# Two-row-half projections, new engine orders and fixed PSUM banks in the per-batch step of a transformer block

**Trace summary.** How to read it: one execution, slowest core, us unless ns; L and a number is a source line. 1 busy time by engine, 2 the same in 40 slices (tenths; PEclk the granted TensorE clock), 3 DMA queues, 4 the chain that set the end, 5 groups by cost and what they waited for, 6 DMA issues and landing times.

```text
span 250.8 us, 5202 instructions
## 1 busy us (share of the span) xinstructions
PE 225.2 (90%) x1561; PEld 179.2 (71%) x1561; DVE 180.1 (72%) x639; ACT 110.6 (44%) x312; POOL 116.2 (46%) x139
## 2 busy tenths in 40 slices
PE   0689999999999999999999999888789999999930
PEld 0434767787977977868968879775389999997510
DVE  2734388989999999999988889886526656655430
ACT  2035453545436247147246272550056766665410
POOL 1322244344133267266353486847106676757460
PEclk9998699999999999999999999999999999999995
DMA  6999999999800002002011394223585676664210
GB/s 145 308 329 359 350 246 354 348 334 295 277 2 3 1 34 96 0 33 97 0 64 66 110 309 170 91 100 128 169 236 148 184 204 172 205 205 124 68 30 13
DMA packets 30973, 40.16 MB, mean 160 GB/s; under 512 B 3929, under 2 KB 26080, under 8 KB 30936
## 3 DMA queue, kind: packets, MB, share of 16 engines
q1 hardware_dynamic: 27704, 31.31, 43.1%
q0 software_dynamic: 3232, 8.41, 9.3%
HBM read 24.80 MB, written 16.22 MB: 164 GB/s over the span
## 4 chain that ended last, share of the span: by engine, by line
PE 58%; DVE 11%; issue 11%; DMA 6%; POOL 4%; SPq 4%; ACT 3%; ACTq 0%; POOLq 0%; DVEq 0%
PE bank L743 12%; PE bank L832 8%; PE bank L786 7%; PE bank L764 6%; PE bank L852 5%; POOL out L677 4%; DMA out<-tok 3%; PE bank L773 3%; PE bank L750 3%; SPq L547 3%; PE bank L804 2%; PE bank L704 2%; DMA w_gu<-in_L_wmod 1%; PE bank L794 1%; DMA tok<-sorted_rows 1%
## 5 line engine op out<-in xcount | busy, mean ns | idle before, releaser
L677 POOL DMA_INDIRECT out<-tok x37 | 36.5, 988 | 31.1 <-DVE tok L1682 19.7
L614 POOL TENSOR_TENSOR arena<-arena 128x512 f32<-128x512 f32 x16 | 20.3, 1267 | 46.7 <-issue 36.9
L628 POOL DMA_INDIRECT sorted_rows<-tok,pos_all x32 | 32.0, 1002 | 11.3 <-issue 8.1
L743 PE MATMUL bank<-arena,late 128*128 128x512 f32 x64 | 35.5, 664 | 1.2 <-ACT arena L1098 0.9
L1017 PE MATMUL bank<-tok,w_gu 128*128 128x128 f32 x256 | 33.9, 276 | 0.9 <-ACT tok L1304 0.9
L832 PE MATMUL bank<-late 128*128 128x256 f32 x128 | 32.7, 380 | 0.0
L1017 PEld LDWEIGHTS bank<-tok,w_gu 128*128 128x128 f32 x256 | 31.1, 192 | 1.3 <-ACT tok L1304 0.8
L1671 DVE TENSOR_TENSOR tok<-tok,bank 128x256 f32<-128x256 f32 x37 | 15.6, 421 | 22.9 <-PE bank L1049 11.6
L1413 DVE TENSOR_TENSOR arena<-bank,tab 128x512 f32<-128x512 f32 x32 | 21.7, 678 | 7.2 <-PE bank L743 7.1
L786 PEld LDWEIGHTS bank<-arena 128*128 128x128 f32 x160 | 21.3, 191 | 7.2 <-issue 6.5
L764 PE MATMUL bank<-arena 128*128 128x128 f32 (+3 forms) x64 | 23.7, 456 | 0.3 <-ACT arena L1109 0.3
(11 more groups left out here) (166 smaller groups left out, 438.6 us busy)
## 6 DMA issues: line engine op xcount, KB each, us to landing
sorted_rows<-w_gu SPq DMA_DIRECT2D x1, 6352.5 KB, 24.9
tok<-sorted_rows SPq DMA_DIRECT2D x32, 192.5 KB, 3.2
w_gu<-in_L_ffn_routed_gate_w SPq DMA_DIRECT2D x4, 1024.0 KB, 13.2
w_gu<-in_L_ffn_routed_up_w SPq DMA_DIRECT2D x4, 1024.0 KB, 11.8
tok<-in_L_attn_x SPq DMA_DIRECT2D x8, 256.0 KB, 5.3
sorted_rows<-sorted_rows SPq DMA_DIRECT2D x20, 48.1 KB
tok<-sorted_rows SPq DMA_DIRECT2D x20, 48.1 KB
out<-tok POOLq DMA_INDIRECT x37
```

What stands on the lines that cost most here:

```text
L614: nc.gpsimd.tensor_tensor(qkt[:, b.k % 2, m], rope_parts[:, 2 * m], rope_parts[:, 2 * m + 1], ALU.add).then_inc(rot_done, 1)
L628: nc.gpsimd.indirect_dma_start(out=sorted_rows, out_offset=bass.IndirectOffsetOnAxis(ap=pos_all[:, b.k, j:j + 1], axis=0), in_=tok[:, b.k, ...
L677: nc.gpsimd.indirect_dma_start(out=out_rows, out_offset=bass.IndirectOffsetOnAxis(ap=rows_in[:, o.k % RING, C_NUM:C_NUM + 1].bitcast(I32), ...
L743: nc.tensor.matmul(to[:, :], w_qk[:, n], ht[:, b.k % 2], start=True, stop=True).then_inc(full, 1)
```

**Old kernel.**

| | before |
|---|---|
| median of 3 runs | 251.62 us (251.06 to 252.21) |
| the profiled execution | 252.57 us, span 250.8 us |
| mean granted TensorE clock | 0.975 of full speed |
| TensorE matmul (PE) | 225.2 us busy, 90% |
| TensorE weight load (PEld) | 179.2 us, 71% |
| VectorE (DVE) | 180.1 us, 72% |
| ScalarE (ACT) | 110.6 us, 44% |
| GpSimd (POOL) | 116.2 us, 46% |
| chain that ended last | PE 58%, DVE 11%, issue 11%, DMA 6%, POOL 4% |

**Task.**

```python
mod = (silu(c) @ wmod).reshape(8, 6, 1, 128)      # sa, ca, ga, sb, cb, gb; ga and gb kept at |.| >= 0.25
h = layernorm(x) * (1 + ca) + sa
# attention: feature = d * 16 + head; a head's outputs come from that head's inputs only
xh = h.reshape(B, T, 8, 16)
q = rope(einsum('btqh,qdh->btdh', xh, w_q).reshape(B, T, 128))   # k likewise; v without rope
# rope pairs feature 2i with 2i+1: r1 = x1 cos - x2 sin, r2 = x1 sin + x2 cos
x = x + ga * softmax(causal(q k^T / sqrt(128))) @ v
h = layernorm(x) * (1 + cb) + sb
shared = (silu(h @ sg) * (h @ su)) @ sd           # inner width 256
logits = h @ gate_w; id = argmax(logits); xs = h * sigmoid(max(logits))
routed = (silu(xs @ rg[id]) * (xs @ ru[id])) @ rd[id]
out = x + gb * (shared + routed)
```

**Modification.** The step is rewritten. The pair (even, odd) structure of the projections is used: queries come as q0 (what the even inputs give, in two copies) and q1 (the odd inputs), each a contraction over 64 rows, on different rows of the array, and written to different banks; keys likewise. The tables of cosines and sines, the weights and the norm's output are laid out for this. Every use of a PSUM bank has a fixed bank. The shared expert's down weights are multiplied by the gate on GpSimd for every batch, so that VectorE's multiply of its output goes. The score is made on ScalarE from a tanh. The one-hot reads and writes the logits' bank. The first norm's statistics of batches 2 to 7, before one in each step, stand in the steps 0 to 3. The orders of all engines' work in a step are new, and the head-mixing weights are loaded by two queues.

```diff
+def step_uses(b):
+    return [
+        ("p2", b - 1, 1), ("p3", b - 1, 2), ("s0", b - 2, 3), ("down", b - 3, 1), ("n1", b + 1, 2), ("pv", b, 1),
+        ("p0", b, 0), ("q0", b + 1, 2), ("q1", b + 1, 3), ("k0", b + 1, 0), ("k1", b + 1, 1), ("s1", b - 2, 2),
+        ("h2", b - 2, 3), ("p1", b, 0), ("n2", b - 1, 1), ("s2", b - 2, 2), ("s3", b - 2, 0)]
...
             def project(b, n):
                 if n == 0:
                     read_out("n1", b)
-                to, full = product_bank(f"p{n}", b)
-                nc.tensor.matmul(to[:, :], w_qk[:, n], ht[:, b.k % 2], start=True, stop=True).then_inc(full, 1)
+                banks = [bank_for(PROJECTED[2 * n + m], b) for m in range(2)]
+                for part in range(2):
+                    cols = slice(part * T // 2, (part + 1) * T // 2)
+                    for m, (to, full) in enumerate(banks):
+                        rows = slice(m * HALF, (m + 1) * HALF)
+                        last = nc.tensor.matmul(to[:, cols], w_qk[rows, n], ht[rows, b.k % 2, cols], start=True, stop=True)
+                        if part:
+                            last.then_inc(full, 1)
...
             def step(b):                                   # TensorE
...
                 if in_range(b, NB):
-                    project(b, 3)
+                    scores(b, 0)
                 if in_range(b + -1, NB):
                     values(b + -1, 2)
                     values(b + -1, 3)
                 if in_range(b, NB):
-                    project_values(b)
+                    scores(b, 1)
+                if in_range(b + -2, NB):
+                    shared_up(b + -2, 0)
                 if in_range(b + -3, NB):
                     shared_down(b + -3)
+                if in_range(b + -2, NB):
+                    rank(b + -2)
                 if in_range(b + 1, NB):
                     normed_t(b + 1)
...
+                    scores(b, 2)
+                    project_values(b)
+                    probs_turned(b, 0)
                 if in_range(b + 1, NB):
                     project(b + 1, 0)
                     project(b + 1, 1)
...
+            def gate_down(b, dest):                        # GpSimd
+                if b.k == 0:
+                    pool.wait_ge(s_shared_w, 48)
+                    pool.wait_ge(rows_out_done, NB // 2)
+                elif b.k < GATED:
+                    bk, before = place_of("down", b + -1)
+                    pool.wait_ge(b_full[bk], before + 1)
+                nc.gpsimd.tensor_tensor(dest.rearrange("p (c n) -> p c n", c=FC), w_sd[:, :, :],
+                                        tok[:, b.k, 0:1, C_GATE:C_GATE + D].broadcast_to([P, FC, D]), ALU.mult
+                                        ).then_inc(sd_gated, 1)
...
-            def sigmoid_exp(b):                            # ScalarE
+            def score_of(b):
                 act.wait_ge(top_done, b.count(1, 1))
-                nc.scalar.activation(top_exp[:, b.k % 2], top_logit[:, b.k % 2], ACT.Exp, scale=-1.0).then_inc(sig_exp, 1)
+                nc.scalar.activation(top_exp[:, b.k % 2], top_logit[:, b.k % 2], ACT.Tanh, scale=0.5).then_inc(sig_tanh, 1)
+                act.wait_ge(sig_tanh, b.count(1, 1))
+                nc.scalar.activation(score[:, b.k % 2], top_exp[:, b.k % 2], ACT.Identity, bias=half_col[:, :], scale=0.5
+                                     ).then_inc(score_done, 1)
...
-            def score_of(b):                               # VectorE
-                dve.wait_ge(sig_exp, b.count(1, 1))
-                V.tensor_scalar(top_den[:, :], top_exp[:, b.k % 2], 1.0, None, ALU.add).then_inc(g_step, 1)
-                dve.wait_ge(g_step, b.count(1, G_STEPS + 1))
-                V.reciprocal(score[:, b.k % 2], top_den[:, :]).then_inc(score_done, 1)
...
-            def shared_out(b):
-                bk, before = product_of("down", b)
-                dve.wait_ge(q_full[bk], before + 1)
-                shared = BQ[bk][:, :].rearrange("p (j d) -> p j d", j=TILES)
-                V.tensor_tensor(shared, shared, tok[:, b.k, :, C_GATE:C_GATE + D], ALU.mult).then_inc(gated, 1)
-                dve.wait_ge(gated, b.count(1, 1))
-                base = tok[:, b.k, :, C_BASE:C_BASE + D]
-                V.tensor_tensor(base, base, shared, ALU.add).then_inc(q_out[bk], 1)
...
             def step(b):                                   # VectorE
-                if in_range(b, NB):
-                    rope_part(b, 0)
                 if in_range(b + -2, NB):
                     normalise(b + -2, 1)
                 if in_range(b + -1, NB):
                     row_max(b + -1, 2)
                 if in_range(b, NB):
-                    rope_part(b, 1)
+                    for n in range(len(PROJECTED)):
+                        rope_part(b, n)
...
+                if b.k == 2:
+                    statistics(At(5), 0)
+                if in_range(b, NB):
+                    row_max(b, 0)
+                if b.k == 0:
+                    statistics(At(2), 0)
                 if in_range(b + -2, NB):
                     choose(b + -2)
...
+                if b.k in (1, 2, 3):
+                    statistics(At({1: 4, 2: 6, 3: 7}[b.k]), 0)
...
                 if in_range(b + -3, NB):
-                    shared_out(b + -3)
+                    gated_out(b + -3, "down", 0, TILES)
...
-                if in_range(b + 2, NB):
+                if b.k == -1:
                     statistics(b + 2, 0)
+                if b.k == 0:
+                    statistics(At(3), 0)
```

More of the change, by code:

```diff
@@ L102 @@
 HALVED = LAST - 1
[L103 to L119, removed]
@@ L121 @@
-DRAIN_USES = [
[L122 to L126, removed]
+GATED = HALVED
+LAYER_NORMS = {norm: n for n, norm in enumerate(
+    (kind, k) for b in range(FIRST_STEP, NB + 1) for kind, k in ((0, b + 2), (1, b)) if 0 <= k < NB)}
@@ L128, with places @@
+USED_BANKS = 7
+def places():
+    made = [use for b in range(FIRST_STEP, NB) for use in step_uses(b) if 0 <= use[1] < NB] + DRAIN_USES
+    used, place = [0] * USED_BANKS, {}
+    for kind, k, bank in made:
+        place[kind, k] = bank, used[bank]
+        used[bank] += 1
+    return place, used
+PLACES, USES_OF_BANK = places()
 SORT_STEPS = 3 + (E.bit_length() - 1) + 19
 EXPERT_STEPS = 4
[L132 to L140, removed]
@@ L143, in product_of, with place_of @@
[L143 to L155, removed]
+def place_of(kind, b):
+    return PLACES[kind, b.k]
+HALF = D // 2
+PROJECTED = ("q0", "q1", "k0", "k1")
@@ L158, in block_program, with halves @@
+def halves(ap):
+    return ap.rearrange("p (i two) -> p two i", two=2)
 def block_program(nc, x, w_q, w_k, w_v, gate_w, sg_w, su_w, sd_w, rg_w, ru_w, rd_w, c, wmod, table, sel, out):
@@ L477, in _ @@
             sp.dma_start(tok[:, 0, :, C_BASE:C_BASE + D], x_tok[:, 0]).then_inc(s_x[0], 16)
[L479 to L483, removed]
+            load_weight_rows(sp, 0)
+            rows_2i = table.rearrange("(i two) n -> two i n", two=2)
+            sp.dma_start(tab[:, 0:C_HEAD], table[:, 0:C_HEAD]).then_inc(s_table, 16)
+            sp.dma_start(tab[:, C_HEAD:C_COS], rows_2i[:, :, C_HEAD:C_COS]).then_inc(s_table, 16)
             sp.dma_start(sel_sb[:, :, :], sel).then_inc(s_sel, 16)
-            sp.dma_start(tab[:, C_COS:], table[:, C_COS:]).then_inc(s_angles, 16)
+            sp.dma_start(tab[0:HALF, C_COS:C_REV], rows_2i[0, :, C_COS:C_REV]).then_inc(s_angles, 16)
+            sp.dma_start(tab[HALF:P, C_COS:C_SIN], rows_2i[1, :, C_SIN:C_REV]).then_inc(s_angles, 16)
+            sp.dma_start(tab[HALF:P, C_SIN:C_REV], rows_2i[1, :, C_COS:C_SIN]).then_inc(s_angles, 16)
+            sp.dma_start(tab[:, C_REV:], table[:, C_REV:]).then_inc(s_angles, 16)
             sp.dma_start(w_router[:, :], gate_w).then_inc(s_router, 16)
@@ L587, in rstd_of @@
             def rstd_of(b, n):
-                pool.wait_ge(aggr_done, layer_norm_turn(b, n))
-                nc.gpsimd.tensor_scalar(var_eps[:, n], mean_var[:, n, :, 1], EPS, None, ALU.add).then_inc(eps_done, 1)
+                pool.wait_ge(aggr_done[n], b.count(1, 1))
+                if n == 0 and b.k > 0:
+                    pool.wait_ge(norm1_done, b.count(1, 0))
+                nc.gpsimd.tensor_scalar(var_eps[:, n], mean_var_of(b, n)[:, :, 1], EPS, None, ALU.add).then_inc(eps_done, 1)
                 pool.wait_ge(eps_done, layer_norm_turn(b, n))
@@ L632, in step @@
             def step(b):
+                if in_range(b + 2, NB):
+                    rstd_of(b + 2, 0)
                 if in_range(b + -4, NB):
                     scatter(b + -4, 0)
-                if in_range(b + 2, NB):
-                    rstd_of(b + 2, 0)
+                if in_range(b + -2, GATED):
+                    gate_down(b + -2, w_sd_now[:, :])
+                if in_range(b + 1, NB):
+                    value_weights(b + 1)
                 if in_range(b + -4, NB):
@@ L800, in route @@
                 read_out("n2", b)
-                pe.wait_ge(rank_step, b.count(5, -2) if b.k else 1)
```

(67 more changed lines are left out.)

306 lines of the change are left out of this document (141 added, 165 removed).

**Forecast.** The prediction took TensorE to bound the steps, VectorE close behind. Overlapping projection halves would save at most 14 us over eight batches, three quarters kept, about 10.5 us, with drain, sort and experts unchanged: 241 us, range 233 to 251 us.

**After the run.** New time over old: 1.008, so slower.

| | before | after |
|---|---|---|
| median of 20 runs | 252.19 us (248.78 to 253.32) | 253.08 us (251.29 to 254.84) |
| ratio after / before | | 1.008 (95% interval 1.0048 to 1.0111) |
| profiled execution, span | 252.57 us, 250.8 us | 251.29 us, 249.0 us |
| mean granted clock | 0.975 | 0.959 |
| TensorE matmul busy | 225.2 us | 217.0 us |

The changed kernel is slower, by 0.35% in the medians of all 20 runs and by 0.8% in the ratio. The ratio counts fast executions alone, and by that some of the slower ones of the kernel before drop out. The changed kernel's profiled execution is the fastest of its 20 runs, so spans of the two profiles are not compared here; steps within them are.

What follows compares the result with a forecast made beforehand.

Steps and rivals of the forecast that it cites:

- Four passes of 512 columns become eight halves that overlap: In the projections: twice as many passes of half the columns, row halves running at the same time, under 3.5 us a batch.
- 1.77 us from each of eight like steps, three quarters of it kept: In TensorE's chain: overlapping row halves save 1.77 us a step, at most 14 us over eight batches, about 10.5 us kept.
- the 17.9 us that the sum went by: Length of a full step before the change, nearly all of it a chain of matmuls on TensorE.
- the 10.5 us that were counted on: Forecast saving of the whole kernel: three quarters of 14 us, the rest left to waits of a new order.
- VectorE falls from 17 to about 15 us a step: In each step VectorE loses the gate's multiply, later four statistics with aggregation, and two score operations: about 2 us.
- 16.1 had been forecast: TensorE's new time in a step, in us, with VectorE's some 15 us below it, both near their limits.
- The new order adds some waits: In the steps: both engines stand near their limits, so waits leave three quarters of the 14 us.
- The strongest way to the other side: Row halves run one after the other, new order with fixed banks adds about 0.4 us a step: 255 us; slower 0.14.

**Why the prediction missed: the idle time of one early step, and a VectorE that shrank by less than was counted.**

The prediction was 241 us, 233 to 251 us, with 0.80 for faster; the kernel took 253.08 us against 252.19, 0.8% slower by the ratio.

**The main cause of the outcome.** In the step from batch 0 to batch 1 TensorE stood idle for 1.69 us until VectorE had done its rotations, and then its granted clock fell to half for some 7 us. With 11 transposes that nothing reads put into that place, the clock stayed full there and the kernel took 250.66 us, ratio 0.9945 (0.9907 to 0.9984) where the changed kernel has 1.008 (1.0048 to 1.0111). That is 2.4 us by the medians and 3.4 us by the ratios, either way more than the measured loss (0.9 and 2.0 us). Of it, 1.75 us show in that step of the two profiles. So the clock made a small gain into a small loss; most of the way from 241 to 253 us has other causes, which follow.

**Four passes of 512 columns become eight halves that overlap: right.** A batch's projections went from 3.5 us to 1.93 us. The Trainium skill, page "TensorE: Matmul & The Clock Gate", section "Why this matters for your kernels", says that matmuls with a small contraction run concurrently when each lies in a row group of its own. By that, the trace agrees: 0.12 us for a pass of 256 columns, against 0.22 us for half of a 512-column pass.

**1.77 us from each of eight like steps, three quarters of it kept: the term that was mis-sized.** At 1.3 us a step, the four late steps should have gained 5.3 us; they gained 3.35 us. The two early steps should have gained 2.6 us; they lost 3.37 us. They are not like the others: the kernel before did them in 12.60 and 16.13 us, not in the 17.9 us that the sum went by. Keeping TensorE busy gave 1.79 us of that loss back. With the projections put back to full contractions inside the new order, the four late steps were 3.41 us longer than in the changed kernel, and the kernel took 256.18 us, ratio 1.0149. Set against the kernel whose TensorE was kept busy, full contractions cost 1.0149 minus 0.9945, 2.0% or about 5 us, and the six steps of the two profiles differ by 4.0 us. By this estimate the halves are worth 4 to 5 us here, not the 10.5 us that were counted on.

**VectorE falls from 17 to about 15 us a step: a third of it came.** From the start of one batch's last values to the next, VectorE was busy for 17.04 us in the kernel before, and for 16.09 us (batch 2 to 3) and 16.80 us (4 to 5) in the changed one. Over the four late steps it went from 67.34 to 64.45 us, 0.7 us a step in place of 2. The gate's multiply went, but other operations became longer. The first norm's operation reads and writes with a stride, 385 ns at the least where 334 was the least before. And operations met GpSimd's work: in the steps where GpSimd had both scatters and rotations to do, a 128x4 tensor_scalar took 1.47 and 2.00 us where it took 0.17 us in the two steps before them, without scatters. With its operand in PSUM, it took 0.17 us beside the same work, two steps fell from 16.97 and 17.48 to 16.57 and 16.58 us, and the kernel (kept busy as well) took 248.93 us, ratio 0.9883. In those two steps VectorE was busy for 15.2 us, as forecast, and TensorE all the time, 16.6 us where 16.1 had been forecast. I had counted operations taken away, each at its old duration, and had not asked what the new order would run beside them. The Trainium skill, page "SBUF — State Buffer", section "Who interferes with whom", says that VectorE and GpSimd share a port pair, that tensor_scalar between SBUF operands can need it, and that the one that comes second blocks until the first is done. The trace agrees on the wait, since the stretched operation ended together with GpSimd's rotation, but not on the order: the operation is recorded from 116.22 us on and that rotation from 116.90 us.

**The new order adds some waits: right in kind, wrong in weight.** I had let waits cost their own length, 0.4 us a step in the worst case. The wait of 1.69 us cost more than itself through the clock that followed.

**The strongest way to the other side named the wrong mechanism.** The row halves were expected to run one after the other. They did not; the time was lost in the early steps, which I had taken for steps like the rest.

**The statistics in the early steps alone are not to blame.** Put back to one batch a step, the kernel took 254.80 us, ratio 1.0100, with the early step still 15.81 us long. Nor is it the place of the rotations alone: with them ahead of the second norm in that step, the wait moved to the second norm and grew from 1.69 to 2.76 us, and the kernel took 254.69 us. In neither order did VectorE get through in time.

**What stays open.** With full contractions the rest of the redesign is 1.5% slower than the kernel before. Its profile, of the slowest of four executions, puts 3.1 us ahead of batch 0 and 2.2 us into the two early steps; which of the new orders and loads at the start cost that was not tried. The changed kernel's start also varies: in an execution of a kernel with the same start (only three small operations of the ranks were written otherwise), batch 0's last values began at 38.30 us and not at 36.88. Why the device time of the changed kernel is 2.92 us more than its span, and 1.84 us with TensorE kept busy, no trace shows. Why the step from batch 5 to 6 stays at 17.1 to 17.2 us was not tried either.

**What to carry to other kernels.**

Work taken from the engine that sets the pace comes back as time only if the engine close behind it shrinks as well; count that engine's operations at the durations they will have beside their new neighbours, not at the old ones. Before trusting a gain per step, go through the filling steps of the pipeline one by one: there a faster TensorE ran into a wait first, and a wait of 1.7 us cost another 1.75 us here, as the clock fell behind it. A few matmuls that nothing reads, put ahead of such a wait, test this in one run.

**What the runs showed of the hardware.**

- After a stretch of 2 us with TensorE busy for 0.67 us, the granted clock went to 0.50 for about 7 us, 14 matmuls taking 2.90 us in place of 1.78; with 1.21 us busy in the same stretch it stayed at 1.00. No limit can be read from these two: from 8 to 10 us of the same profile TensorE was busy for 0.51 us, and the clock stayed at 1.00 up to 22 us.
- In all 44 executions of the four kernels whose profiles show that fall of the clock in the early step, the device time was 2.3 to 3.3 us more than the span. In the 20 executions of the three changed kernels that kept it at 1.00 there, and in 36 of the kernel before, it was 1.76 to 1.90 us more.
- A scalar_tensor_tensor with both tensor operands in SBUF waited beside GpSimd's scatter and rotation just as the tensor_scalar did: 1.49 and 2.00 us for 128x4 elements. With a PSUM operand neither did (0.16 and 0.17 us). Beside a scatter's issue alone the tensor_scalar took 0.17 us.
- Two contractions of 64 rows on different halves of the array, each into a bank of its own, ran at 0.12 us for a float32 pass of 256 columns, each pass with its own weight load.
